# Softmax attention: the product of probabilities and values in three f16 parts

### Which function is being tuned?

```python
def _L1_attn_ref(x, rms_w, wq, bq, wk, bk, wv, bv, wo, bo):
    residual = x
    xn = rms_norm(x, rms_w)
    q = (xn @ wq + bq).reshape(B, S, NUM_HEADS, HEAD_DIM)
    k = (xn @ wk + bk).reshape(B, S, NUM_HEADS, HEAD_DIM)
    v = (xn @ wv + bv).reshape(B, S, NUM_HEADS, HEAD_DIM)
    q, k = apply_rope(q), apply_rope(k)
    scores = jnp.einsum('bshd,bthd->bhst', q, k) / jnp.sqrt(jnp.asarray(HEAD_DIM, dtype=x.dtype))
    causal = jnp.tril(jnp.ones((S, S), dtype=bool))[None, None]
    scores = jnp.where(causal, scores, -jnp.inf)
    probs = jax.nn.softmax(scores, axis=-1)
    out = jnp.einsum('bhst,bthd->bshd', probs, v).reshape(B, S, KEY_DIM)
    return out @ wo + bo + residual
```

### Which lines change?

Probabilities and values are held as f16 pairs (hi, lo), and `weigh` makes hi x hi, hi x lo and lo x hi as 12 f16 matmuls a head. ScalarE runs each exponential twice, once into f32 and once into f16; GpSimd subtracts the f16 from the f32 to give the low part. VectorE writes a value tile as f32, casts it to f16 and subtracts. The maxima are shifted by a constant, so that the exponentials reach up to 2^10. The additions of the output bias and the root of the next layer norm move into GpSimd's head loop, and VectorE's steps between the heads have two empty places ahead of the normalisation.

```diff
-        val = s.sb("val", [P, TT, HEADS, STACK], F32)
+        val_hi, val_lo = (s.sb(n, [P, TT, HEADS, STACK], F16) for n in ("val_hi", "val_lo"))
...
-        prob = s.sb("prob", [P, 2, TT, T], F32)
+        prob = s.sb("prob", [P, 2 * PROB_AT[TT]], F32)
+        prob_hi, prob_lo = (s.sb(n, [P, 2 * PROB_AT[TT]], F16) for n in ("prob_hi", "prob_lo"))
...
+        def key_tile(tiles, h, k):
+            at = (h % 2) * PROB_AT[TT] + PROB_AT[k]
+            return tiles[:, at:at + T - k * P]
...
                 for k in range(TT):
-                    mm = pe.matmul(o_ps[rows(h), k * P:T], val[:, k, h, :], prob[:, h % 2, k, k * P:T],
-                                   start=(k == 0), stop=(k == TT - 1))
+                    pe.matmul(o_ps[rows(h), k * P:T], val_hi[:, k, h, :], key_tile(prob_hi, h, k), start=(k == 0), stop=False)
+                for k in range(TT):
+                    pe.matmul(o_ps[rows(h), k * P:T], val_lo[:, k, h, :], key_tile(prob_hi, h, k), start=False, stop=False)
+                wait(pe, ev["plo_ready"], i, (h + 1) * TT)
+                for k in range(TT):
+                    mm = pe.matmul(o_ps[rows(h), k * P:T], val_hi[:, k, h, :], key_tile(prob_lo, h, k), start=False, stop=(k == TT - 1))
...
-                        act.activation(prob[:, h % 2, k, k * P:T], t_ps[k][:, k * P:T], ACT.Exp, scale=SCORE_SCALE).then_inc(ev["exp_done"].sem, 1)
+                        act.activation(key_tile(prob, h, k), t_ps[k][:, k * P:T], ACT.Exp, scale=SCORE_SCALE)
+                        act.activation(key_tile(prob_hi, h, k), t_ps[k][:, k * P:T], ACT.Exp, scale=SCORE_SCALE).then_inc(ev["exp_done"].sem, 1)
...
-                for t in range(TT):
-                    wait(pool, ev["ln_out"], i, t + 1)
-                    pool.tensor_tensor(res[:, t, :], res[:, t, :], bo[:, :], ALU.add).then_inc(ev["res_ready"].sem, 1)
+                for h in range(HEADS):
+                    for k in range(TT):
+                        wait(pool, ev["exp_done"], i, h * TT + k + 1)
+                        pool.tensor_tensor(key_tile(prob_lo, h, k), key_tile(prob, h, k), key_tile(prob_hi, h, k), ALU.subtract).then_inc(ev["plo_ready"].sem, 1)
+                    if RES_AT <= h < RES_AT + TT:
+                        t = h - RES_AT
+                        wait(pool, ev["ln_out"], i, t + 1)
+                        pool.tensor_tensor(res[:, t, :], res[:, t, :], bo[:, :], ALU.add).then_inc(ev["res_ready"].sem, 1)
+                    if h == (TT if first else 2 * TT) and not last:
+                        ln.rstd(pool, i + 1)
                 if not last:
-                    ln.rstd(pool, i + 1)
...
-                dve.scalar_tensor_tensor(out=val[:, t, :, 0:HD], in0=t_ps[t][:, :].rearrange("p (h f) -> p h f", f=HD), scalar=1.0 / (XS * WS),
-                                         in1=bv[:, :].rearrange("p (h f) -> p h f", f=HD), op0=ALU.mult, op1=ALU.add).then_inc(ev["v_ready"].sem, 1)
+                if t >= 1:
+                    wait(dve, ev["v_ready"], i, t)
+                dve.scalar_tensor_tensor(out=val_f, in0=t_ps[t][:, :].rearrange("p (h f) -> p h f", f=HD), scalar=1.0 / (XS * WS),
+                                         in1=bv[:, :].rearrange("p (h f) -> p h f", f=HD), op0=ALU.mult, op1=ALU.add).then_inc(ev["v_f"].sem, 1)
+                wait(dve, ev["v_f"], i, t + 1)
+                dve.tensor_copy(val_hi[:, t, :, 0:HD], val_f).then_inc(ev["v_hi"].sem, 1)
+                wait(dve, ev["v_hi"], i, t + 1)
+                dve.tensor_tensor(val_lo[:, t, :, 0:HD], val_f, val_hi[:, t, :, 0:HD], ALU.subtract).then_inc(ev["v_ready"].sem, 1)
...
                 if h % GRP == GRP - 1:
                     wait(dve, ev["mx_ready"], i, (h + 1) * TT)
+                    top = mx[:, g % 2, :, :]
+                    dve.tensor_scalar(top, top, -1.0, PROB_BITS * math.log(2) / SCORE_SCALE, ALU.mult, ALU.add).then_inc(ev["mx_neg"].sem, 1)
+                    wait(dve, ev["mx_neg"], i, g + 1)
...
-                between = behind[TT + 1:] + [lambda t=t: residual(t) for t in range(TT)] + ([] if last else ln.steps(dve, i + 1))
+                ahead = [] if last else ln.steps(dve, i + 1)
+                between = behind[TT + 1:] + [lambda t=t: residual(t) for t in range(TT)] + ahead[:TT + 1] + [pause] * 2 + ahead[TT + 1:]
```

More of the change, by code:

```diff
@@ L10 @@
 from contextlib import ExitStack
+import math
 import numpy as np
@@ L1531 @@
 SCORE_SCALE = 2.0 / HD ** 0.5
+PROB_BITS = 10
+RES_AT = 7
+PROB_AT = tuple(k * T - P * k * (k - 1) // 2 for k in range(TT + 1))
 NEG = -1e30
@@ L1591, in _ @@
                     pool.memset(m, 0.0).then_inc(future_ready, 1)
-                pool.memset(val[:, :, :, :], 1.0).then_inc(future_ready, 1)
-                pool.wait_ge(future_ready, 7)
+                pool.memset(val_hi[:, :, :, :], 1.0).then_inc(future_ready, 1)
+                pool.memset(val_lo[:, :, :, :], 0.0).then_inc(future_ready, 1)
+                pool.wait_ge(future_ready, 8)
                 for e in range(2):
@@ L1603, in _ @@
                     for part in range(2):
-                        pool.wait_ge(future_ready, 10 + 5 * e + part)
+                        pool.wait_ge(future_ready, 11 + 5 * e + part)
                         some = pick[r, e:GRP:2, :]
@@ L1607, in _ @@
                                            pattern=[[-2, GRP // 2], [0, P]], channel_multiplier=1).then_inc(future_ready, 1)
-                    pool.wait_ge(future_ready, 12 + 5 * e)
+                    pool.wait_ge(future_ready, 13 + 5 * e)
                 pool.affine_select(out=ident_h[:, :], in_=ident_h[:, :], compare_op=ALU.not_equal, fill=1.0, base=0,
@@ L1632, in rope_attention @@
         ln = LayerNormFront(s, x_sb, ident, half, rms=RMS_EPS)
-        prob = s.sb("prob", [P, 2, TT, T], F32)
-        qb = prob[:, 0, 0:2, :]
-        prod_a, prod_b = (prob[:, 0, 2 + n, :].rearrange("p (b h j) -> p b h j", b=2, h=HEADS) for n in range(2))
+        prob = s.sb("prob", [P, 2 * PROB_AT[TT]], F32)
+        prob_hi, prob_lo = (s.sb(n, [P, 2 * PROB_AT[TT]], F16) for n in ("prob_hi", "prob_lo"))
+        qb = prob[:, 0:2 * T].rearrange("p (b t) -> p b t", b=2)
+        prod_a, prod_b = (prob[:, (2 + n) * T:(3 + n) * T].rearrange("p (b h j) -> p b h j", b=2, h=HEADS) for n in range(2))
+        val_f = prob[:, 4 * T:5 * T].rearrange("p (h f) -> p h f", f=HD)
         rot = s.sb("rot", [P, 2, HEADS, HALF], F32)
@@ L1656, in rope_attention @@
         ev = s.counters(proj_done=NKQ, qb_ready=NKQ, a_ready=NKQ, b_ready=NKQ, rot_ready=NKQ, hi_ready=NKQ, lo_ready=NKQ,
-                        v_done=TT, v_ready=TT, root_ready=1, rs1_ready=1, ln_out=TT, res_ready=TT,
+                        v_done=TT, v_f=TT, v_hi=TT, v_ready=TT, plo_ready=HEADS * TT, mx_neg=GROUPS, root_ready=1, rs1_ready=1, ln_out=TT, res_ready=TT,
                         stack_turned=2 * SC, kT_ready=SC, qT_ready=SC, score_ready=HEADS * TT, mx_ready=HEADS * TT, nm_hi=2 * GROUPS, nm_ready=GROUPS,
@@ L1945, in maxima @@
                     for e in range(2):
-                        dve.tensor_scalar(hi[e], top[e], -1.0, None, ALU.mult).then_inc(ev["nm_hi"].sem, 1)
+                        dve.tensor_copy(hi[e], top[e]).then_inc(ev["nm_hi"].sem, 1)
                     wait(dve, ev["nm_hi"], i, 2 * (g + 1))
                     for e in range(2):
-                        ins = dve.scalar_tensor_tensor(out=lo[e], in0=top[e], scalar=-1.0, in1=hi[e], op0=ALU.mult, op1=ALU.subtract)
+                        ins = dve.tensor_tensor(lo[e], top[e], hi[e], ALU.subtract)
                     ins.then_inc(ev["nm_ready"].sem, 1)
@@ L2012, in residual, with pause @@
                                       ALU.subtract, ALU.mult).then_inc(ev["ln_out"].sem, 1)
-                between = behind[TT + 1:] + [lambda t=t: residual(t) for t in range(TT)] + ([] if last else ln.steps(dve, i + 1))
+                def pause():
+                    pass
+                ahead = [] if last else ln.steps(dve, i + 1)
+                between = behind[TT + 1:] + [lambda t=t: residual(t) for t in range(TT)] + ahead[:TT + 1] + [pause] * 2 + ahead[TT + 1:]
                 for h in range(HEADS):
```

### What does the profiler show before the change?

How to read it: one execution, slowest core, us unless ns; L and a number is a source line. 1 busy time by engine, 2 the same in 40 slices (tenths; PEclk the granted TensorE clock), 3 DMA queues, 4 the chain that set the end, 5 groups by cost and what they waited for, 6 DMA issues and landing times. The chain is left out here.

```text
span 3940.0 us, 54707 instructions
## 1 busy us (share of the span) xinstructions
PE 3276.0 (83%) x19159; PEld 1806.9 (46%) x19200; DVE 2441.5 (62%) x4887; ACT 1380.4 (35%) x2821; POOL 1121.2 (28%) x984
## 2 busy tenths in 40 slices
PE   5778878788777279999499989989989558999998
PEld 3646646556556034444244444444444223444443
DVE  5566776676676668887666666666666586333232
ACT  4244343343342333333233433443443343111121
POOL 2133133232232357777410110101101064111111
PEclk9789898888898589999789989989989779999999
DMA  3000000000000200000100000000000031000000
GB/s 129 1 1 1 1 0 0 0 0 0 0 0 1 86 1 0 0 0 0 55 1 1 1 1 1 1 1 1 1 1 1 18 83 33 11 21 11 11 11 22
DMA packets 27644, 50.23 MB, mean 13 GB/s; under 512 B 3640, under 2 KB 8504, under 8 KB 27448
## 3 DMA queue, kind: packets, MB, share of 16 engines
q1 hardware_dynamic: 27448, 47.77, 3.8%
HBM read 39.37 MB, written 8.39 MB: 12 GB/s over the span
## 5 line engine op out<-in xcount | busy, mean ns | idle before, releaser
L1775 PE MATMUL ra_o<-ra_prob,ra_val 128*64 128x512 f32 (+3 forms) x1024 | 333.9, 474 | 0.0
L1940 DVE TENSOR_REDUCE ra_mx<-ra_s 128x1 f32<-128x128 f32 (+3 forms) x512 | 238.9, 489 | 120.8 <-PE ra_s L1732 110.7
L2337 DVE SCALAR_TENSOR_TENSOR fp_h<-fp_up,fp_silu 128x512 f32<-128x512 f32 x88 | 60.8, 691 | 394.4 <-issue 196.7
L2293 POOL TENSOR_TENSOR fp_h_lo<-fp_h,fp_h_hi 128x512 f16<-128x512 f32 x88 | 108.5, 1233 | 513.9 <-ACT fp_h_hi L2269 513.9
L1728 PE MATMUL ra_s<-ra_kT,ra_qT 64*128 64x128 f16 (+3 forms) x512 | 179.0, 354 | 72.2 <-DVE ra_mx L1940 57.7
L1775 PEld LDWEIGHTS ra_o<-ra_prob,ra_val 128*64 128x64 f32 x1024 | 138.7, 146 | 175.2 <-issue 146.2
L1859 ACT ACTIVATE ra_prob<-ra_t 128x512 f32<-128x512 f32 (+3 forms) x512 | 188.5, 436 | 48.0 <-PE ra_t L1748 46.5
L1375 PE MATMUL tf_y<-tf_w,tf_h_lo 128*128 128x512 bf16 x512 | 194.0, 379 | 11.9 <-DVE tf_h_lo L1495 10.5
L1450 POOL TENSOR_TENSOR tf_sq<-tf_h 128x512 f32<-128x512 f32 x120 | 178.3, 1486 | 80.7 <-DVE tf_h L1490 79.5
L2223 PE MATMUL fp_gate<-fp_xT_hi,fp_w_hi 128*128 128x512 f16 x352 | 140.8, 400 | 71.5 <-POOL fp_w_lo L2124 70.7
L1395 PE MATMUL tf_z<-tf_xT_hi,tf_w 128*128 128x512 f16 x512 | 195.3, 381 | 1.4 <-DVE tf_xT_lo L213 1.4
(11 more groups left out here) (420 smaller groups left out, 9104.4 us busy)
## 6 DMA issues: line engine op xcount, KB each, us to landing
fp_words<-fp_words SPq DMA_DIRECT2D x33, 256.0 KB
io_x<-x SPq DMA_DIRECT2D x8, 1024.0 KB, 14.4
out<-io_x SPq DMA_DIRECT2D x8, 1024.0 KB, 4.3
fp_scl<-fp_scales SPq DMA_DIRECT2D x33, 128.0 KB
tq_stage<-W_fc_T SPq DMA_DIRECT2D x16, 256.0 KB, 5.9
tq_stage<-W_proj_T SPq DMA_DIRECT2D x16, 256.0 KB, 3.2
dq_stage<-w_delta SPq DMA_DIRECT2D x4, 774.0 KB, 8.1
rq_stage<-w_qkv SPq DMA_DIRECT2D x4, 768.0 KB, 6.9
```

Source lines behind the costliest of these rows:

```text
L1775: mm = pe.matmul(o_ps[rows(h), k * P:T], val[:, k, h, :], prob[:, h % 2, k, k * P:T], start=(k == 0), stop=(k == TT - 1))
L1940: dve.reduce_max(mx[:, g % 2, t, h % GRP:h % GRP + 1], s_ps[t % 2][:, 0:(t + 1) * P], AX).then_inc(ev["mx_ready"].sem, 1)
```

### How long did it take before?

| | before |
|---|---|
| three runs, median (lowest to highest) | 3941.06 us (3940.58 to 3942.74) |
| the profiled execution's own time, and its span | 3941.94 us, 3940.0 us |
| busy in the span: TensorE, VectorE, ScalarE, GpSimd | 3276.0, 2441.5, 1380.4, 1121.2 us |
| granted TensorE clock, mean | 0.896 |
| window 2303 to 2443 us (one trip of this layer), busy: TensorE, VectorE, ScalarE, GpSimd | 129.31, 90.50, 57.88, 16.02 us |
| granted TensorE clock in that window | 0.91 |
| `weigh` (L1775): matmul instructions, their busy time in the span | 1024, 333.9 us |
| exponentials (L1859): instructions, busy time in the span | 512, 188.5 us |
| a value tile out of PSUM (L1933, 128x512 f32), on VectorE | 0.69 us |

### Faster or slower?

The kernel now needs 2.5% more time.

The change made the kernel slower: 4041.21 us (four runs, 4032.52 to 4046.98) against 3941.53 us for the kernel before (four runs), a ratio of 1.0251 with a 95% interval of 1.0232 to 1.027. That is 100 us more, 12.5 us for each of the 8 sequences on average. The profiled execution has a span of 4040.3 us at a mean granted clock of 0.882 (before 0.896; 1 is TensorE's full clock).

The account below looks back on a forecast made before the run. TensorE was taken to bound the head loop, then ScalarE and VectorE: 7 us less, against value writes and a last-head wait, net 3 us for each of 8 sequences, 24 us. Predicted 3915 us, range 3855 to 3975.

Parts of the forecast that it names:

- The three products need 1.6 us a head, 0.7 less: Head loop, TensorE: 3 x 1280 columns in f16 at 0.21 us per 512-column matmul, against about 2.3 us in f32.
- GpSimd's subtraction takes 3.3 us a head and hides behind ScalarE: Head loop: 1.23 us for 512 columns, about 3.3 us a head, hidden behind ScalarE's about 4.4 us.
- The values cost 3 us a sequence ahead of the query transposes: Value tiles: VectorE's three operations instead of one add 1.1 us for four tiles, some 3 us ahead of query transposes.
- The pace passes from TensorE to ScalarE and VectorE, and the loop takes 7 us less: Head loop: TensorE needs 3.6 us a head, ScalarE about 4.4, VectorE some 4.5 in middle heads; loop 82 to 75 us.
- The last head waits about 1 us for GpSimd: End of the head loop: a wait of about 1 us for GpSimd, counted against the gain.
- The way to the other side: Head loop: idle TensorE gets its lower clock more often, about 7 us a head; no loop gain, 3975 us; slower 0.27.

### Why was the prediction wrong?

The prediction was 3915 us, 26 us less than before (its own sum gives 24), with 0.65 on faster; measured were 4041 us. The main cause: the f16 products are worth 31 us (3909.2 against 3940.1 us, measured with none of the three additions in the kernel), and the three additions that feed them cost 132 us (4041.2 against 3909.2 us). Left out one at a time, GpSimd's subtractions gave back 65 us, the two more passes over the values 46, the second exponentials 45. These prices hold beside the other two additions: with the values in one pass and one set of exponentials, leaving out the subtractions too gave back only 21 us (3930.6 to 3909.2).

- **The three products need 1.6 us a head, 0.7 less.** Nearly right: 1.75 us against 2.30, 0.55 less. Less of it reached the time than 0.55 x 16 = 9 us a sequence: 31 us in all are 4 us a sequence. With the products alone a head that nothing else holds up took 3.55 to 3.73 us instead of 4.10 to 4.28, the full gain, but the seventh head of a middle sequence stayed at 4.9 us in both.
- **GpSimd's subtraction takes 3.3 us a head and hides behind ScalarE.** This is the step that failed most. Its duration was right (3.4 us), and TensorE waits only 2.3 us in six sequences for its results. But while GpSimd subtracts, many of VectorE's operations from SBUF take longer: scaling 128x512 0.52 to 0.87 us (before and after), casting the 128x8 maxima 0.17 to 0.42 us (without the subtractions and with them). Within the changed kernel's own trace the 48 casts that had a GpSimd instruction beside them took 498 ns on average, the 16 that had none 174. VectorE's busy time in one head loop is 49 us without the subtractions and 59 with them, for the same 105 instructions. TensorE's wait for the negated maxima goes from 0.9 to 23.6 us in six sequences, 3.8 us a sequence of the 5.6 by which the loop is longer (75.6 and 81.2 us). With the subtractions kept and their results read by nobody the time was 4039.6 us, with the subtractions left out 3976.3: the cost lies in the running beside, not in the waiting. The operations with a PSUM source stayed as they were (the 128x512 maximum 689 ns before and after), and so did two with one input from SBUF (the reciprocals 917 and 915 ns, the layer norm's statistics 682 ns). The Trainium skill, "SBUF — State Buffer", "Who interferes with whom", says that copies, casts and `tensor_scalar` in a mode that uses two ports, and two-input operations with both inputs in SBUF, contend with GpSimd for a shared pair of ports, and that `tensor_reduce` never does on this chip. The traces agree with the first two, as far as durations show them: the scaling, the cast and the subtraction grew (517 to 872, 174 to 417, 190 to 287 ns). The maximum, a `tensor_reduce`, did not, but it reads from PSUM here, so it does not test the last point.
- **The values cost 3 us a sequence ahead of the query transposes.** Mis-sized: with the two passes alone added to the kernel before, a middle sequence took 6.6 us more (150.2 against 143.6 us) and the kernel 49 us. Two things were missed. The two passes take some 1.2 us a tile, close to the forecast's 1.1 (which the prediction wrote as for four tiles, though its 3 us need it for each), but all four tiles stand in TensorE's way, since after each of them VectorE still has to copy turned queries: TensorE's waits for these went from 1.5 to 6.6 us a sequence, 5.1 more. And TensorE got slower beside these gaps: for nearly the same matmuls it was busy 10.7 us instead of 9.1 while keys and queries are turned, where the granted clock went from 1.00 to 0.89, and 12.4 instead of 10.9 while the first heads' maxima are made behind that, where it went from 0.68 to 0.57.
- **The pace passes from TensorE to ScalarE and VectorE, and the loop takes 7 us less.** The pace was right in the undisturbed heads: 4.1 to 4.3 us before, and 3.9 to 4.0 after, where ScalarE has no idle time. The loop was wrong: it is 4.5 us longer (76.7 to 81.2 us in a middle sequence). With the three products and none of the additions it was 70.6 us, near the gain that was forecast; with the second exponentials and the value passes, but no subtractions, 75.6; with all three 81.2. Added in this order, the second exponentials took most of the gain, since a pace of 3.9 to 4.0 us is only 0.3 below the old one, and the slower VectorE took more than the rest. In the changed kernel the second exponentials cost 45 us; added alone to the kernel before they cost 6.
- **The last head waits about 1 us for GpSimd.** Over-sized: TensorE's waits for the low parts were 0.4 us at most.
- **The way to the other side** was given as a lower clock and a loop that gains nothing, 3975 us. The clock in the loop did fall, from 0.89 to 0.86, but its fall does not account for the length of the loop: without the subtractions the loop ran at 0.87 and was 5.6 us shorter, and with the products alone it ran at 0.88 and was 10.6 us shorter.

The kernel before already held the warning. Its VectorE groups for the same operation in two layers, the ternary feed-forward, where GpSimd squares and adds up 128x512 tiles beside it, and the softmax attention, where GpSimd was nearly idle, and then that work of GpSimd:

```profile
L178 DVE TENSOR_SCALAR tf_ln_x<-io_x,tf_ln_mv,tf_ln_rs 128x512 f32 x24 | 34.3, 1430 | 0.0
L178 DVE TENSOR_SCALAR ra_ln_x<-io_x,ra_ln_mv,ra_ln_rs 128x512 f32 x24 | 12.0, 520 | 7.4 <-POOL ra_ln_rs L191 7.4
L1455 POOL TENSOR_TENSOR tf_total<-tf_total,tf_sq 128x512 f32<-128x512 f32 x120 | 164.4, 1370 | 9.4
```

What stays open: how the 24 us by which the three costs overlap (65 + 46 + 45 = 156 against 132) divide among them, and how much of the 45 us of the second exponentials belongs to the subtractions, which were 10 per cent shorter in the run without that set. The small moves of the change (the bias additions and the layer norm's root in GpSimd's head loop, the negation of the maxima, the two empty places) stand in every run of the changed kernel, so their price is inside the 31 us and was not measured apart. It need not be nothing: with the products alone, 8 of the 32 negations ran beside a bias addition and took 1.08 us, the other 24 took 0.17.

### What carries over to other kernels?

Work that is put on an idle engine is not free because its result is in time. Look in the trace for the same operation of VectorE in a stretch where GpSimd is busy and one where it is idle, and price VectorE's operations by the first. A format that makes a matmul cheaper has to be charged with everything that makes its operands, each in the stage where it runs: here 31 us were won and 132 paid. Where TensorE waits for VectorE's next copy, each pass more on VectorE counts in full: here four tiles at some 1.2 us more made 5.1 us of waits, and the granted clock was lower in the same stages (0.89 for 1.00, 0.57 for 0.68).

### What did the runs show of the hardware?

- By ratio some of VectorE's smallest operations suffered most beside GpSimd: a cast of 128x8 grew from 174 to 417 ns and a scaling of 128x16 from 175 to 519 (without the subtractions and with them), where the scaling of 128x512 grew from 517 to 872; a subtraction of 128x8 grew less, from 190 to 287. GpSimd itself was hardly longer for it: 1166 ns on average for the 512-column subtraction, against 1156 ns for those of the same form in the fp4 layer of the kernel before that had no VectorE instruction beside them.
- Two instructions of ScalarE on the same 512 columns, one into f32 and one into f16, follow each other by 0.49 us though each lasts 0.59, so a set of four exponentials costs 1.4 us and a second set as much again; the f16 output was neither shorter nor longer.
